# Cross-attention: where the weighted groups stand among the score and maxima pairs in steps without side work

## The diff under test

In a step that computes maxima and follows a step with scores, the order on TensorE is now always: first score pair, first maxima pair, weighted groups of the step before, second score pair, second maxima pair. Until now only steps with side work, and those right behind a "quads" or "out" step, had it; the other steps had: first score pair, both maxima pairs, second score pair, weighted groups. The orders on the other engines, the waits and the instructions are the same.

```diff
                 extra = extra_of(step) or ("none",)
-                behind = extra_of(step - 1) or ("none",)
-                spread = has_maxima(step) and has_scores(step - 1) and (extra[0] in ("v", "qk", "quads", "out") or behind[0] in ("quads", "out"))
+                spread = has_maxima(step) and has_scores(step - 1)
                 if has_scores(step):
                     scores(step, 0)
                 if has_maxima(step):
```

## What the kernel has to compute

```python
q = jnp.einsum('oc,bct->bot', Wq, target) + bq[None, :, None]
k = jnp.einsum('oc,bcs->bos', Wk, source) + bk[None, :, None]
v = jnp.einsum('oc,bcs->bos', Wv, source) + bv[None, :, None]
...
dot = jnp.einsum('bhdt,bhds->bhts', q, k) / math.sqrt(HEAD_DIM)
mask = target_mask[:, :, :, None] * source_mask[:, :, None, :]
dot = mask * dot - (1.0 - mask) * NEG
amap = jax.nn.softmax(dot, axis=-1) * mask
out = jnp.einsum('bhts,bhds->bhdt', amap, v)
...
x = x + _L0_xattn_ref(_layernorm(x, axis=-1), ctx_2048, ...)
x = x + _L0_ffn_ref(_layernorm(x, axis=-1), ...)
x = x + _L1_xattn_ref(_layernorm(x, axis=-1), ...)
x = x + _L1_ffn_ref(_layernorm(x, axis=-1), ...)
```

## The kernel as it stood

| Quantity | Value |
|---|---|
| median of 3 runs | 2079.29 us (2077.39 to 2080.51) |
| the profiled execution, its own time | 2077.42 us |
| its span in the trace | 2075.7 us |
| TensorE busy over the span | 1922.6 us (93%) |
| VectorE busy | 1085.4 us (52%) |
| ScalarE busy | 773.8 us (37%) |
| 200 to 250 us (attention): TensorE, VectorE, ScalarE busy | 47.83, 42.01, 37.72 us of 50 |
| the same stretch, granted TensorE clock | 1.00 |

### One profiled run, no edit

How to read it: one execution, slowest core, us unless ns; L and a number is a source line. 1 busy time by engine, 2 the same in 40 slices (tenths; PEclk the granted TensorE clock), 3 DMA queues, 4 the chain that set the end, 5 groups by cost and what they waited for, 6 DMA issues and landing times. The chain is left out here.

```text
span 2075.7 us, 28041 instructions
## 1 busy us (share of the span) xinstructions
PE 1922.6 (93%) x10181; PEld 1440.3 (69%) x10182; DVE 1085.4 (52%) x1635; ACT 773.8 (37%) x1333; POOL 445.6 (21%) x381
## 2 busy tenths in 40 slices
PE   4899999997899999999979999994999999999996
PEld 3344444433688888888868878873898988898874
DVE  6888888884423223233365656565444444443442
ACT  2577777776212112121133333321332333332331
POOL 3222211200000000000027777751020120221111
PEclk7899999998899999999989999996999999999998
DMA  7444433311100101000147899963342443442431
GB/s 200 78 81 81 79 76 74 60 20 62 61 0 0 61 0 61 0 0 20 39 115 209 238 232 242 237 168 132 111 123 81 116 114 101 135 132 75 114 96 21
DMA packets 90739, 199.49 MB, mean 96 GB/s; under 512 B 16649, under 2 KB 26985, under 8 KB 90633
## 3 DMA queue, kind: packets, MB, share of 16 engines
q1 hardware_dynamic: 80088, 176.88, 31.2%
q0 software_dynamic: 8960, 18.89, 4.9%
q10 hardware_dynamic: 1584, 2.36, 0.6%
HBM read 151.14 MB, written 23.33 MB: 84 GB/s over the span
## 5 line engine op out<-in xcount | busy, mean ns | idle before, releaser
L471 DVE TENSOR_REDUCE a_maxima<-a_ring 128x2 f32<-128x1024 f32 x256 | 305.2, 1221 | 35.4 <-PE a_ring L621 35.4
L381 ACT ACTIVATE a_weights<-a_score_ps 128x512 f32<-128x512 f32 x468 | 254.2, 595 | 104.3 <-PE a_score_ps L649 98.8
L1692 PE MATMUL c_y<-c_toeplitz,c_kv_hi 128*128 128x512 f32 (+2 forms) x768 | 215.1, 361 | 0.7 <-ACT c_v_t L1488 0.7
L1033 DVE TENSOR_TENSOR f_inter<-f_silu,f_gu_ps 128x512 f32<-128x512 f32 x64 | 44.0, 688 | 320.3 <-ACT f_silu L943 320.3
L2133 DVE TENSOR_TENSOR e_inter<-e_silu,e_unit 128x320 f32<-128x320 f32 (+1 forms) x88 | 50.8, 578 | 261.7 <-PE e_unit L2196 240.8
L943 ACT ACTIVATE f_silu<-f_gu_ps 128x512 f32<-128x512 f32 x64 | 38.3, 598 | 377.8 <-PE f_gu_ps L1075 377.8
L2056 POOL DMA_INDIRECT out<-e_y,r_add_rows x40 | 64.7, 1618 | 502.7 <-DVE e_y L2150 493.9
L2196 PE MATMUL e_unit<-e_x_hi,e_gu_hi 128*128 (+1 forms) x704 | 157.9, 346 | 8.4 <-issue 7.4
L1692 PEld LDWEIGHTS c_y<-c_toeplitz,c_kv_hi 128*128 128x128 f32 x768 | 136.4, 191 | 34.6 <-DVE c_prod L1602 12.6
L2196 PE MATMUL e_unit<-e_x_lo,e_gu_hi 128*128 (+1 forms) x704 | 158.3, 347 | 0.0
L2196 PE MATMUL e_unit<-e_x_hi,e_gu_lo 128*128 (+1 forms) x704 | 158.1, 347 | 0.0
(11 more groups left out here) (278 smaller groups left out, 3573.4 us busy)
## 6 DMA issues: line engine op xcount, KB each, us to landing
r_raw<-in_experts SPq DMA_DIRECT2D x64, 768.0 KB, 4.3
r_raw<-in_ctx_heads SPq DMA_DIRECT2D x128, 256.0 KB, 5.8
c_toeplitz<-k_split SPq DMA_DIRECT2D x32, 512.0 KB, 8.0
f_raw<-in_ffn SPq DMA_DIRECT2D x16, 768.0 KB, 6.6
a_ctx_raw<-in_ctx SPq DMA_DIRECT2D x8, 512.0 KB, 3.5
a_stack0q<-a_qk_hi SPq DMA_DIRECT2D x64, 64.0 KB, 2.3
a_stack1k<-a_qk_hi SPq DMA_DIRECT2D x64, 64.0 KB, 2.3
a_stack1q<-a_qk_hi SPq DMA_DIRECT2D x64, 64.0 KB, 2.3
```

The source lines that it names most:

```text
L381: act.activation(weights[:, step % 2, 2 * u + half, :], score_ps[:, (2 * pair + half) % BANKS, :], ACT.Exp, scale=SCALE).then_inc(exp_done, 1)
L471: dve.tensor_reduce(maxima[:, h // 8, :, h % 8 // 2, tc], unit_banks(("max", m, i)), AX.X, ALU.max).then_inc(taken, 1)
L1033: dve.tensor_tensor(inter[:, par, :], silu[:, par, :], gu_ps[:, bank(g, t, m), 1, :], ALU.mult).then_inc(mult_done, 1)
L1692: pe.matmul(y[:, mc * P:T], products[:, h % 2, mc, cols], toeplitz[:, slot, part, 0:T - mc * P], start=(mc == k == 0), stop=False)
```

## A guess before measuring

The prediction took attention steps without side work to be bound by score banks that ScalarE's exponentials free. Its terms, 7.9 us, −2 us and +3 us, were given as about +8 us, hence 2087 us, range 2082 to 2091.

## On the chip

The kernel now needs 0.53% more time.

The changed kernel took 2088.49 us (median of 12 runs, 2086.19 to 2103.26) against 2078.22 us for the kernel before over the same number (2069.9 to 2087.33). The ratio is 1.0053, with a 95% interval of 1.0038 to 1.0068: 8 to 14 us slower.

The account below looks back on a forecast made before the run.

Parts of the forecast that it names:

- a loop through ScalarE: Attention stage, steps without side work: a score pair needs a bank that the first exponential frees, 1.20 us after the pair before.
- The price of a plain step: Attention steps without side work: 1.66 + 1.20 = 2.86 us instead of 2.68, 0.18 us more, 7.9 us over 44 steps.
- The gain in the step with the small transpose: Attention, one step in each of seven batches: the transpose fills the wait and wins about 0.3 us, −2 us in all.
- The step behind it: Step after the small transpose: loses about 0.4 us as ScalarE's 0.60 us evacuation queues; +3 us with similar late steps.
- The sum of +8 us: Whole kernel: the attention stage becomes about 8 us longer and the stages behind it just start later.
- 7.9 − 2 + 3: Attention stage, us: 44 steps at 0.18, less the small transpose's gain, plus the loss behind it and in similar late steps.
- The way to the other side: Exponentials and VectorE's maxima don't hold TensorE: steps without side work fall to about 2.4 us, time 2068 us; faster 0.07.

## Looking back

### Why the prediction held, and where its sum was off

The prediction said slower, 2087 us, within 2082 to 2091; the kernel took 2088.49 us. The main cause is the one that it named: a loop through ScalarE paces the plain steps of the attention, those without side work. In a step TensorE runs two score pairs, whose exponentials ScalarE takes; two maxima pairs, whose row maxima VectorE takes out of a ring of two PSUM units; and the weighted groups of the step before. The kernel keeps three PSUM banks for score pairs, each pair takes two, and so it starts only when the first exponential of the pair before is done, about 1.2 us after that pair. The old order put two maxima pairs into the one distance between score pairs (1.25 us) and the weighted groups into the other (1.43 us), and neither stood much over the loop. The new order puts the weighted groups and one maxima pair into the one (1.67 us) and only a maxima pair of 0.33 us into the other, which cannot shrink below 1.19 us. Hence 2.86 us instead of 2.68, with 0.46 us of idle TensorE in most of these steps.

Three measurements show it. TensorE's waits for the exponentials rose from 6.3 to 18.9 us between 60 and 450 us. With the exponentials cut to 64 of 512 columns in both orders, the distance from the second score pair to the next step fell from 1.19 to 0.82 us in the new order, and the 44 changed steps differed between the orders by 2.9 us instead of 11.2. And with both maxima pairs moved into the longer distance, the plain step rose further, to 3.10 us, though TensorE's waits for VectorE did not grow (15.1 us in all between 60 and 450 us, against 15.5 in the changed kernel).

The page "Perfetto Trace Analysis" of the Trainium skill, section Optimization Strategy, says that one gap repeating on the engine that ought to be saturated can mean that there isn't enough SBUF or PSUM for the next tile. The trace agrees: a gap of 0.45 to 0.46 us stands behind the last maxima pair of plain steps in seven of the eight batches, and it ends when an exponential frees a bank. No run here added a bank.

Point by point:

- The price of a plain step, forecast as 0.18 us, held: a plain step went from 2.68 to 2.86 us. It could be read from one step that had the new order and no side work already, the one right behind the first transposes of weighted sums (step 11 of a batch), whose successor waited 0.45 us.
- The gain in the step with the small transpose was forecast as about 0.3 us below the plain price, so 0.12 us in all; it was 0.14 to 0.15 us (3.00 to 2.86).
- The step behind it is where the prediction failed, in size and in what held it. It forecast about 0.4 us beyond the plain price, because ScalarE's evacuation of the weighted sums, queued behind the last exponentials, would hold the weighted groups. It is 0.81 us in all, 0.63 beyond the plain price, and what held it longest was VectorE: the transpose also takes a ring unit, so the next maxima pair falls on the unit that the late second maxima pair of the transpose's step still holds. That maxima pair began 0.54 us late (0.87 us behind the score pair, where a plain step has 0.33), and the evacuation was over 0.37 us before the weighted groups started. With short exponentials in the new order, where the evacuation ended 1.3 us ahead, this step was still 0.49 us longer than the next. With the old order back in the step with the transpose and in this one, this one fell from 3.49 to 2.69 us; that takes away both holds and does not tell them apart.
- The evacuation was a second hold, hidden under the first. With both maxima pairs ahead of the weighted groups, where this step has no ring wait, it did hold the groups, by 0.08 us. It ended 0.93 us behind the step's first score pair there, as in the changed kernel, and the groups started 0.05 us later; in a plain step of the changed kernel they start 0.67 us behind that pair. An estimate from these rows for the evacuation alone is 0.93 + 0.05 − 0.67, some 0.3 us, near the forecast 0.4; no run measured it alone.
- Not in the sum: the step with the first transposes of weighted sums (step 10), whose order is unchanged, is 0.23 us longer in six batches (1.4 us). Its second score pair now waits 0.19 us for exponentials: a copy on ScalarE (1.06 us) queues behind the last exponentials of the step before, a plain one, which now come later against the start of step 10.
- The last plain step of a batch (step 15) costs 0.26 us instead of 0.18. The wait at its end is 0.55 us instead of 0.46. The cause of the 0.09 us was not isolated.
- The sum of +8 us was low. Its own terms, 7.9 − 2 + 3, make 8.9. In the traces the 44 steps gave +11.2 us, and step 10 another 1.4; the term most off is the step behind the transpose, whose seven cases came to 4.4 us beyond the plain price, where 7 times 0.4, so 2.8, was forecast. The medians differ by 10.3 us. That the time was met within 1.5 us is therefore in part luck: runs of one kernel differ by more than that.
- The way to the other side, where the exponentials don't hold the new order, fell: they do. Only cut exponentials brought a plain step near it, to 2.48 us.

### What to carry to other kernels

Where buffers are reused through another engine, as the score banks are here, each distance between uses has a floor, and the step is the sum of the larger of work and floor in each distance (1.25 + 1.43 us before, 1.67 + 1.19 after). So the work should be shared evenly between the distances: an order whose short distance side work fills elsewhere costs time where nothing fills it. Whether the new order pays in the steps with side work, no run here tested. A step that already runs in the new order without side work gives the price beforehand; look also at which ring unit an extra user shifts the next one to.

### What the runs showed of the hardware that was not expected

With the exponentials cut to 64 of 512 columns, in either order, steps 4 and 5 of the first six batches became much longer (step 4 of the second batch, old order: 5.69 us against 3.17 with whole exponentials). In step 4 VectorE splits the row maxima into two parts, which TensorE then transposes. VectorE and GpSimd in the third batch, old order with short exponentials, timeline:

```profile
202.68 2.27 DVE L478 TENSOR_SCALAR a_nmax_hi<-a_maxima 128x32 fp32r<-128x32 f32 x1
204.98 0.42 DVE L480 SCALAR_TENSOR_TENSOR a_nmax_lo<-a_maxima,a_nmax_hi 128x32 fp32r<-128x32 f32 x1
```

```profile
202.54 2.37 POOL L310 TENSOR_TENSOR a_src_lo<-a_ctx_raw,a_src_hi 128x1024 fp32r<-128x1024 f32 x1 [5.05 <-ACT a_src_hi L349]
```

A 128x32 scaling that took 181 to 182 ns in all 16 executions before took 2.27 us when it began 0.14 us behind a GpSimd subtraction, and ended when that did. The page "SBUF — State Buffer" of the Trainium skill, section Who interferes with whom, says that `tensor_scalar` can enter a mode that needs the port pair shared with GpSimd, and that whichever issues first holds it for its whole instruction while the other fully blocks. The trace agrees: 2.27 us instead of 0.18. TensorE then waited 1.79 us for a ring unit, and in the 6 us behind it (206 to 212 us) its granted clock was 0.55 of full speed on average, so mostly the lower of its two levels (1.2 and 2.4 GHz), against 1.00 in the 8 us ahead; its weighted groups took 1.93 us there. In the kernel before, the two only just missed each other: the scaling began at 197.31 us and VectorE's next operation on the maxima at 197.53, each 0.2 us long, and the GpSimd subtraction began at 197.93. In the kernels with short exponentials they met.
